# Two layer norms of a graph and expert kernel: the first scaled by ScalarE, the second by VectorE two tiles per item

## The edit

Four things change. ScalarE scales `x0` of the next group, as rstd * x + shift, between its two copies of the high part of `y2`; GpSimd makes shift = -mean * rstd with one more small multiply behind the inverse root. VectorE keeps the scaling of `z`, with two tiles in each of the items 5 to 8 (before: 2, 3 and 3 in the items 6, 7 and 8), first those of one batch, then those of the other, and each batch is announced by itself to TensorE. The statistics of `x1` move out of the items 1 and 2 into the second Horner product, each tile's behind the sum of the next tile. The variance moves from item 3 to item 1. The mean is kept with its sign turned, so that the scaling adds it.

```diff
--- before.py
+++ after.py
@@ -108,6 +108,7 @@
         mv = sb("mv", [P, 2, 3, T])
         ve = sb("ve", [P, 2, T])
         rstd = sb("rstd", [P, 2, T])
+        shift = sb("shift", [P, T])
         zT = sb("zT", [P, 2, GB, N], F32R)
         zT_next = sb("zT_next", [P, 2, N], F32R)
         rt = sb("rt", [P, 6, T, E])
@@ -208,7 +209,7 @@
         H8_BANK = [4, 5, 6, 7]
         REP_ITEMS = [0, 2, 6, 8, 14]
         REP_BANK, REP_PE = [3, 7], 6
-        Z_ITEM = 11
+        Z_SCALE, Z_ITEM = 5, 11
         UP_BANK, SUM_BANK = [4, 5, 6], [0, 1]
         X0_BANK, X0_SETUP = [0, 5], [6, 7]
         CREP_BANK, FR_BANK, V2_BANK = [1, 2, 3], [2, 0, 7], 2
@@ -330,6 +331,9 @@
             def inverse_root(n, g):
                 pool.wait_ge(ln_ve[n], g + 1)
                 nc.gpsimd.tensor_tensor(rstd[:, n, :], ve[:, n, :], nhalf[:, :], ALU.pow).then_inc(ln_rstd[n], 1)
+                if n == 0:
+                    pool.wait_ge(ln_rstd[0], 2 * g + 1)
+                    nc.gpsimd.tensor_tensor(shift[:, :], mv[:, 0, 0, :], rstd[:, 0, :], ALU.mult).then_inc(ln_rstd[0], 1)
 
             def low_x0(g):
                 for b in range(GB):
@@ -339,7 +343,7 @@
 
             def residual(h):
 
-                pool.wait_ge(z_ready, h + 1)
+                pool.wait_ge(z_ready, GB * h + GB)
                 pool.wait_ge(out_add, 1 + GB * h)
                 nc.gpsimd.tensor_tensor(res, x1, z, ALU.add).then_inc(res_ready, 1)
 
@@ -380,6 +384,13 @@
 
             act.wait_ge(cols_ready, 1)
             nc.scalar.activation(node[:, 0, :], cols[:, A_COL:A_COL + NT], ACT.Exp, scale=-1.0).then_inc(sig_exp, 1)
+
+            def scale_x0(g):
+                act.wait_ge(ln_rstd[0], 2 * g + 2)
+                for t in range(T):
+                    last = nc.scalar.activation(x0[:, t // GB, t % GB, :], xn[:, t // GB, t % GB, :], ACT.Identity,
+                                                bias=shift[:, t:t + 1], scale=rstd[:, 0, t:t + 1])
+                last.then_inc(x0_ready, 1)
 
             def high_x0(g):
                 act.wait_ge(x0_ready, g + 1)
@@ -501,6 +512,8 @@
                     high(y2s[:, 0, 2 * p:2 * p + 2], Q[:, 2, 2 * p:2 * p + 2]).then_inc(y2_hi, 1)
                     if p == 0 and not first:
                         copy_comb(g - 1)
+                    if p == 0 and not final:
+                        scale_x0(g + 1)
                 if not final:
                     high_x0(g + 1)
                 for t in range(NT):
@@ -551,28 +564,34 @@
                 v.tensor_tensor(mv[:, n, 0, :], mean_e, mean_o, ALU.add).then_inc(ln_own[n], 1)
                 dve.wait_ge(ln_own[n], LN_OWN * g + T + 1)
                 v.tensor_tensor(mv[:, n, 1, :], mv[:, n, 1, :], mv[:, n, 1, :], ALU.mult)
-                v.tensor_scalar(mv[:, n, 0, :], mv[:, n, 0, :], 0.5, None, ALU.mult)
+                v.tensor_scalar(mv[:, n, 0, :], mv[:, n, 0, :], -0.5, None, ALU.mult)
                 v.tensor_scalar(mv[:, n, 2, :], mv[:, n, 2, :], 1.0 / D, EPS, ALU.mult, ALU.add).then_inc(ln_own[n], 1)
                 dve.wait_ge(ln_own[n], LN_OWN * g + T + 2)
                 v.scalar_tensor_tensor(out=ve[:, n, :], in0=mv[:, n, 1, :], scalar=0.25, in1=mv[:, n, 2, :],
                                        op0=ALU.mult, op1=ALU.add).then_inc(ln_ve[n], 1)
 
-            def ln_scale(n, dst, src, t):
-                return v.tensor_scalar(dst[:, t // GB, t % GB, :], src[:, t // GB, t % GB, :],
-                                       mv[:, n, 0, t:t + 1], rstd[:, n, t:t + 1], ALU.subtract, ALU.mult)
-
             def norm_x_stats(g, b):
                 dve.wait_ge(x_in[b], 16 * g + 16)
                 for t in range(NT):
                     ln_stats(0, g, xn, t * GB + b)
 
-            def norm_x_scale(g, part, parts):
-                if part == 0:
-                    dve.wait_ge(ln_rstd[0], g + 1)
-                for t in range(T * part // parts, T * (part + 1) // parts):
-                    last = ln_scale(0, x0, xn, t)
-                if part == parts - 1:
-                    last.then_inc(x0_ready, 1)
+            def normalise(n, dst, src, t):
+                return v.tensor_scalar(dst[:, t // GB, t % GB, :], src[:, t // GB, t % GB, :],
+                                       mv[:, n, 0, t:t + 1], rstd[:, n, t:t + 1], ALU.add, ALU.mult)
+
+            def scale_first_x0():
+                dve.wait_ge(ln_rstd[0], 1)
+                for t in range(T):
+                    last = normalise(0, x0, xn, t)
+                last.then_inc(x0_ready, 1)
+
+            def scale_z(g, b, half):
+                if b == 0 and half == 0:
+                    dve.wait_ge(ln_rstd[1], g + 1)
+                for t in (2 * half, 2 * half + 1):
+                    last = normalise(1, z, x1, GB * t + b)
+                if half == 1:
+                    last.then_inc(z_ready, 1)
 
 
             own = [0]
@@ -625,7 +644,7 @@
             for t in range(NT):
                 diagonal(t)
             v.tensor_copy(pick[:, :], ident[0:GB * V, 0:C])
-            norm_x_scale(0, 0, 1)
+            scale_first_x0()
             low_lt(0, [0])
             for b in range(GB):
                 dve.wait_ge(x0_hi, b + 1)
@@ -805,23 +824,6 @@
                 dve.wait_ge(sc_hi, ITEMS * h + i + 1)
                 low(scs[:, i % RING, 1, :], scaled[:, i % 3, :], scs[:, i % RING, 0, :]).then_inc(sc_lo, 1)
 
-            def norm_x1(g, part):
-
-                if part in (1, 2):
-                    if part == 1:
-                        dve.wait_ge(x1_add, NT * g + NT)
-                    for t in range(4 * part - 4, 4 * part):
-                        ln_stats(1, g, x1, t)
-                elif part == 3:
-                    ln_var(1, g)
-                elif 6 <= part < 9:
-                    if part == 6:
-                        dve.wait_ge(ln_rstd[1], g + 1)
-                    for t in range(T * (part - 6) // 3, T * (part - 5) // 3):
-                        last = ln_scale(1, z, x1, t)
-                    if part == 8:
-                        last.then_inc(z_ready, 1)
-
             def experts(h, g=None, more=False):
 
 
@@ -829,8 +831,10 @@
                     scale_item(h, i, g is None and i < REP_PE)
                     if i >= 1:
                         item_low(h, i - 1)
-                    if g is not None:
-                        norm_x1(g, i)
+                    if i == 1 and g is not None:
+                        ln_var(1, g)
+                    if Z_SCALE <= i < Z_SCALE + 4 and g is not None:
+                        scale_z(g, (i - Z_SCALE) // 2, (i - Z_SCALE) % 2)
                     if i in (Z_ITEM + 1, Z_ITEM + 2) and g is not None:
                         low_z(g, i - Z_ITEM - 1)
                 item_low(h, ITEMS - 1)
@@ -876,8 +880,6 @@
                         route_on(g - 1, 2 + i)
                     if not final and i == 2:
                         ln_var(0, g + 1)
-                    if not final and i >= 4:
-                        norm_x_scale(g + 1, i - 4, 4)
                     if i == T - 3:
                         low_y2(0)
                 low_y2(1)
@@ -895,21 +897,26 @@
                     if t >= 1:
                         low_y1(t - 1)
                 low_y1(NT - 1)
+                def x1_stats(t):
+                    dve.wait_ge(x1_add, NT * g + t + 1)
+                    for b in range(GB):
+                        ln_stats(1, g, x1, GB * t + b)
+
                 dve.wait_ge(xq_ready, g + 1)
                 for t in range(NT):
                     dve.wait_ge(h8_mm, NT * g + t + 1)
                     v.tensor_tensor(x1[:, t], bank[H8_BANK[t]][:, 0:W].rearrange("p (b c) -> p b c", c=D),
                                     Q[:, 0, t], ALU.add).then_inc(x1_add, 1)
-                    if first:
-                        dve.wait_ge(x1_add, NT * g + t + 1)
-                        for tb in (2 * t, 2 * t + 1):
-                            ln_stats(1, g, x1, tb)
+                    if t >= 1:
+                        x1_stats(t - 1)
+                x1_stats(NT - 1)
                 if first:
-                    norm_x1(g, 3)
+                    ln_var(1, g)
                     for b in range(GB):
                         low_x0t(g + 1, b)
-                    for part in range(6, 9):
-                        norm_x1(g, part)
+                    for b in range(GB):
+                        for half in range(2):
+                            scale_z(g, b, half)
                     for k in range(2):
                         low_gt(g + 1, k, k)
                     for b in range(GB):
@@ -1070,7 +1077,7 @@
                 last.then_inc(ct_mm, 1)
 
             def transpose_z(g, b):
-                pe.wait_ge(z_ready, g + 1)
+                pe.wait_ge(z_ready, GB * g + b + 1)
                 for t in range(NT):
                     last = pe.transpose(bank[ZT_BANK[b]][:, t * P:(t + 1) * P], z[:, t, b, :], ident[:, :])
                 last.then_inc(zt_mm, 1)
```

## The computation

```python
# x: (16, 512, 128), adj: (512, 512); 8 experts, the best 2 of each token
x = x + gnn(layernorm(x))        # 8 Euler steps
x = x + moe(layernorm(x))        # z = layernorm(x) are the tokens

def layernorm(x, eps=1e-5):
    return (x - mean(x)) / sqrt(var(x) + eps)

def gnn(x0):
    h = x0 @ fc_w.T + fc_b
    for _ in range(8):
        ax = adj @ h             # per batch
        f = alph * 0.5 * (ax - h) + h @ w_eff - h + x0
        h = h + f / 8
    return h

def moe(z):
    out = z
    for e in range(8):
        out = out + combine[:, e:e + 1] * (gelu(z @ w1[e] + b1[e]) @ w2[e] + b2[e])
    return out
```

## The kernel as it stood

| what | value |
|---|---|
| time, median of 3 runs | 604.12 us (604.06 to 604.66) |
| profiled execution: its time, its span | 604.2 us, 602.0 us |
| granted TensorE clock, mean | 0.992 |
| PE busy | 556.9 us, 93% |
| DVE busy | 462.5 us, 77% |
| ACT busy | 289.9 us, 48% |
| POOL busy | 97.0 us, 16% |
| ACT, copy of a 128x512 high part from `Q` (L379) | 632 ns each |
| POOL, inverse root of 128x8 (L332) | 1848 ns each |
| DVE, scaling of one 128x128 tile of `x0` (L561), 130 to 270 us | 601 ns each |
| DVE, scaling of one 128x128 tile of `z` (L561), 130 to 270 us | 336 ns each |

### Profiler output for the unedited kernel

The page is one execution under the profiler, slowest core; times in us unless marked ns, Lnnn a source line. Parts: engine busy times, 40 slices in busy tenths (PEclk is TensorE's granted clock), DMA queues, the critical chain, the costliest instruction groups (busy, mean ns, idle before and its releaser), DMA issues.

```text
span 602.0 us, 9379 instructions
## 1 busy us (share of the span) xinstructions
PE 556.9 (93%) x3023; PEld 477.7 (79%) x3023; DVE 462.5 (77%) x1186; ACT 289.9 (48%) x477; POOL 97.0 (16%) x59
## 2 busy tenths in 40 slices
PE   3999999898999899998999899998999899998797
PEld 2778998886898688986899688986899688986575
DVE  5799776779676995779676995779676994579785
ACT  4422122268423772268423782268423782158674
POOL 2330221401113101401113101401113101101100
PEclk9999999999999999999999999999999999999989
DMA  6100010260104500360103500260103400250141
GB/s 186 36 0 1 0 36 1 102 211 5 35 3 142 172 17 17 95 213 8 35 2 139 174 17 17 97 202 16 35 2 139 139 17 19 100 182 0 41 172 36
DMA packets 25758, 43.14 MB, mean 72 GB/s; under 512 B 1462, under 2 KB 20236, under 8 KB 23820
## 3 DMA queue, kind: packets, MB, share of 16 engines
q1 hardware_dynamic: 25740, 42.91, 21.3%
HBM read 38.45 MB, written 4.46 MB: 71 GB/s over the span
## 4 chain that ended last, share of the span: by engine, by line
PE 68%; DVE 21%; issue 7%; ACT 3%; DMA 1%; SPq 0%; DVEq 0%; ACTq 0%
PE bank L935 20%; PE bank L937 20%; PE bank L936 20%; DVE scs L539 7%; DVE work L800 4%; PE bank L1061 2%; DVE bn L543 2%; DVE scr L561 2%; DVE x L561 2%; PE bank L954 1%; PE bank L1075 1%; PE bank L1081 1%; ACT scs L379 1%; ACT work L476 1%; DMA work<-in_adj_dram 1%
## 5 line engine op out<-in xcount | busy, mean ns | idle before, releaser
L379 ACT ACTIVATE scs<-work 128x512 fp32r<-128x512 f32 (+1 forms) x129 | 82.8, 642 | 36.3 <-DVE work L800 35.4
L476 ACT ACTIVATE work<-bank,cols 128x512 f32<-128x512 f32 x128 | 87.0, 680 | 27.2 <-PE bank L937 27.1
L539 DVE TENSOR_TENSOR scs<-work,scs 128x512 fp32r<-128x512 f32 x128 | 87.3, 682 | 1.3
L800 DVE TENSOR_TENSOR work<-work,GT 128x512 f32<-128x512 f32 x90 | 60.9, 681 | 8.4 <-ACT work L476 7.9
L935 PE MATMUL bank<-M,GT 128*128 128x384 f32 x192 | 65.7, 342 | 0.1
L936 PE MATMUL bank<-M,GT 128*128 128x384 f32 x192 | 65.0, 339 | 0.0
L937 PE MATMUL bank<-M,GT 128*128 128x384 f32 x192 | 65.0, 338 | 0.0
L539 DVE TENSOR_TENSOR GT<-bank,GT 128x512 fp32r<-128x512 f32 x48 | 32.2, 687 | 42.4 <-ACT GT L379 42.4
L332 POOL TENSOR_TENSOR rstd<-ve,nhalf 128x8 f32<-128x8 f32 x16 | 29.6, 1848 | 213.8 <-DVE ve L557 213.8
L379 ACT ACTIVATE GT<-bank 128x512 fp32r<-128x512 f32 x48 | 27.7, 594 | 67.8 <-PE bank L937 63.6
L935 PE MATMUL bank<-scs,w2s 128*128 128x512 f32 x128 | 53.2, 416 | 5.2 <-DVE scs L539 5.2
(11 more groups left out here) (187 smaller groups left out, 1331.3 us busy)
## 6 DMA issues: line engine op xcount, KB each, us to landing
GT<-comb_rows SPq DMA_DIRECT2D x8, 1536.0 KB, 7.0
Q<-comb_rows SPq DMA_DIRECT2D x16, 512.0 KB, 6.0
GT<-comb_rows SPq DMA_DIRECT2D x7, 1024.0 KB, 6.3
xn<-in_x_dram SPq DMA_DIRECT2D x16, 256.0 KB, 7.7
out_dram<-outs SPq DMA_DIRECT2D x16, 256.0 KB, 2.2
GT<-comb_rows SPq DMA_DIRECT2D x7, 512.0 KB, 4.3
work<-in_adj_dram SPq DMA_DIRECT2D x4, 256.0 KB, 5.1
Q<-in_L_ffn_w_dram SPq DMA_DIRECT2D x2, 512.0 KB, 5.7
```

The lines of the kernel that those rows point to most:

```text
L379: return nc.scalar.activation(dst, src, ACT.Copy)
L476: nc.scalar.activation(hid[:, i % 2, :], bank[UP_BANK[i % 3]][:, :], ACT.Gelu, bias=cols[:, B1_COL + e:B1_COL + e + 1]).then_inc(gelu_done, 1)
L539: return v.tensor_tensor(dst, src, hi.bitcast(FP32), ALU.subtract)
L800: v.tensor_tensor(scaled[:, i % 3, :], hid[:, i % 2, :], bank[REP_BANK[i % 2]][:, :] if by_pe else rep(i), ALU.mult).then_inc(sc_ready, 1)
```

## Measured

Change in run time: -1.6%.

The kernel after took 593.79 us (median of 4 runs, 593.41 to 596.35) against 604.39 us: a ratio of 0.9838, interval 0.9814 to 0.9862. It is 10.6 us faster; 18 us had been forecast.

What follows compares the result with a forecast made beforehand. TensorE was taken to bound the kernel, standing still about 25 us for VectorE. 604.1 - 6.3 (second Horner product) - 11.9 (experts) = 585.9 us; predicted 586.0 us, range 582 to 591.

Steps and rivals of the forecast that it cites:

- the larger of the two terms of the sum: Experts: two blocks of four statistics leave VectorE's gapless run, saving 1.7 us in each of seven groups, 11.9 us.
- the smaller term: Second Horner product: TensorE's 1.0 us wait for y2's second half goes in seven iterations, 7 us, counted as 6.3.
- A sum of all waits (25 us): Whole span: if TensorE did not wait again before the logits, all 25 us would go, giving 579 us.
- The first failed step: Second Horner product: scaling on ScalarE ends the y2 subtraction about 1.8 us earlier, removing TensorE's 1.0 us wait; 6.3 us counted.
- The rival: Waits-filled experiment: denser TensorE makes the chip lower the clock; half-clock stretches stay or increase, 594 to 597 us; no chance given.
- the feared table loads: ScalarE's Identity needs table loads before and after, 1.28 us each; with GpSimd's 2 us multiply, 610 us; slower 0.03.
- The prediction's own bound: ScalarE, second Horner product: eight scalings at most 0.63 us each fit before its copy, even after 2 us on GpSimd.

## Looking back

### Why the prediction was wrong

The forecast was 586.0 us; the kernel took 593.8 us, 10.6 us less than before instead of 18. The direction and, nearly, the larger of the two terms of the sum were right; the smaller term was about twice too large, and a cost was not in the sum at all.

**The main cause of the measured gain: the statistics of x1 left the chain that bounds.** Moving the statistics of x1 out of VectorE's gapless chain in the experts into its idle time in the second Horner product was priced at 1.7 us a group, with TensorE to wait ahead of the logits instead of ahead of the z transposes. The stretch from VectorE's last sum of x1 to the logits fell from 23.80 to 22.20 us, 1.6 us a group or 11.2 us in seven, and the new wait of 0.82 us stands ahead of the logits. The priced 1.7 us counted two blocks of four statistics at 0.86 us each; the operation behind such a block starts 0.78 us after it, which makes 1.56 us, and VectorE's gapless run up to the last low part of z fell by 1.54 us (21.54 to 20.00 us). A sum of all waits (25 us) would have been far off: what the chain gave is what VectorE, which bounds it, saved. This is read from the rows; no run put the statistics alone back.

**The first failed step: with the scaling of x0 on ScalarE, the subtraction of y2's second half was to end 1.8 us earlier and TensorE's whole wait of 1.0 us for it to go (6.3 us).** The prediction blamed the 2.68 us of VectorE's last pair of x0 scalings on GpSimd's sum beside it, and then moved the next VectorE operation into that same place at its undisturbed 0.68 us. It took 2.32 us there, and ended 3.58 us behind the start of the last Q sum instead of 3.76. TensorE still waited 0.95 us; the stretch from VectorE's last sum of the products Q to its first sum of y1 became 0.18 us shorter, and the next one, to its first sum of x1, 0.28 us, 3.2 us in seven groups instead of 6.3. With GpSimd's sum made to follow the subtraction, the same subtraction took 0.69 us, the wait was gone and the stretch fell from 4.64 to 3.40 us.

The size of this term is less sure than its mechanism. With the scaling alone put back on VectorE the two stretches grew by 2.7 us in seven groups, but the kernel took 599.19 us, 5.4 us more; one more fall of the clock accounts for 1.6 us of it, and the rest isn't told apart from the spread between runs. Nor is all of the 0.28 us the scaling's: in the last group, where neither kernel has x0 to scale, that stretch fell as well, from 5.83 to 5.63 us, with TensorE's 128x256 matmuls of y2 starting 0.113 us apart instead of 0.118. Why they did is not shown.

The trace of the kernel before held the answer. Its last group has no x0 to scale, and there the subtraction stands alone beside GpSimd's sum; timeline of VectorE and of GpSimd:

```profile
522.10 2.39 DVE L539 TENSOR_TENSOR scs<-Q,scs 128x512 fp32r<-128x512 f32 x1 [0.70 <-ACT scs L379]
```

```profile
521.55 2.39 POOL L361 TENSOR_TENSOR Q<-Q,xg 128x1024 f32<-128x1024 f32 x1 [18.22 <-DVE Q L874]
```

Its stretch from the last Q sum to the first y1 sum was 4.72 us against 4.82 in the groups with scaling: the gain to be had was 0.1 us, readable beforehand. Not every VectorE operation is held: while GpSimd made its low parts of x0, a sum of a PSUM bank and an SBUF tile took its usual 0.42 us, and a 128x256 subtraction of two SBUF tiles in the same stretch took 0.60 us instead of 0.42. The Trainium skill, "GPSIMD Engine Reference", section "Specifications", says that GpSimd shares its SBUF interfaces with VectorE and contends with it where a VectorE instruction has two SBUF inputs or runs in a 2-port mode. The subtractions and the sum from PSUM agree with it; in which mode the scalings ran no row here shows.

**The missing term: the clock, 4.7 us in the profiled run.** In the profiled run after the change the granted clock stood at the 1.2 GHz level for some 3.4 us behind the logits in the groups 2, 4 and 6, and each time the way from the logits to the next Q took 21.23 us instead of 19.67: 3 x 1.56 = 4.7 us. Its other three runs had a lower mean clock (0.983, 0.977 and 0.983, against 0.988), so it was low for longer in them, though two of them took no longer (593.41 and 593.49 us, against 594.08). In the kernel before the clock stayed at 2.4 GHz in all these groups; its 1.71 us wait stood 6.8 us ahead of the output transposes, which with the logits and the first x0 transposes filled 2.8 us without a gap. The change took that wait away and put 1.15 us of waits (0.33 and 0.82) right into those transposes and logits, so that over four microseconds TensorE was busy for 2.85 us, mostly with small matmuls. With the two waits filled by five unused 128x512 matmuls in each of the groups 1 to 6 the kernel fell to 588.85 us, although it did more work; and with GpSimd's sum and low parts of x0 made to start later in both kernels, filling took the time from 591.0 to 580.4 us. The rival, that the chip slows a denser TensorE, fell with that: the densest of the kernels, busy for 64.4 of 64.5 us a group, kept its full clock in every one of the groups 1 to 6. The waits are not the whole condition: the same four microseconds did not lower the clock in group 1, 3 or 5, and in the profiled run with the waits filled it still fell behind one of two stretches that were both busy for 4.68 of 4.80 us. So something beside the kernel's own timing has a part in it; no run here isolates that. The Trainium skill, "TensorE: Matmul & The Clock Gate", section "What's actually happening", says that a monitor of the array's activity sets the clock to half or full, and that it runs free of the kernel's start. The two levels agree with these rows; the second would fit falls in only some of equal groups, but no run here tests it.

**What was right.** ScalarE had the room: eight scalings took 3.20 us and ended 1.5 us before its next copy; GpSimd's extra multiply took 0.20 us, and the feared table loads did not come. The prediction's own bound would not have shown this: eight at 0.63 us make 5.0 us, while ScalarE stood idle for 4.64 us ahead of that copy in the kernel before. They fit because one took 0.40 us and the multiply far less than the 2 us allowed.

Put together: 604.1 - 3.2 - 11.2 + 4.7 = 594.4 us, against the measured 593.8 us. That it comes so near is in part luck: two differences of the profiled runs that the sum leaves out nearly cancel, a start 1.15 us later and 1.4 us less in the last group, where the clock fell for 3.4 us instead of 6.8. With GpSimd's passes later and the waits filled it took 580.4 us; the terms at full clock give 604.1 - 3.2 - 11.2 - 8 x 1.24 = 579.8 us.

What stays open: how the spread between the runs of one kernel (up to 6 us with the waits left in place) divides over the groups, since only one run of each was profiled.

### What to carry to other kernels

Where a row is long because another engine runs beside it, ask what comes into that place when the row is taken out: here the delay belonged to the place and was handed to the next operation, and moving the other engine's pass gave 1.24 us a group where moving the victim gave 0.18. Read the first and the last iteration, which often lack just the work that a change will remove. A wait that moves from among large matmuls to transposes and other small matmuls may not move for free: sum up TensorE's thin stretch around the new place, and fill or split it if the granted clock falls behind it.

### What the runs showed of the hardware

- A 128x512 VectorE subtraction with both inputs in SBUF took 0.68 us alone and 2.32 to 2.39 us when started beside a 128x1024 GpSimd sum of 2.39 us; it ended 0.55 us behind that sum, as if it had waited for its end. A pair of 128x128 scalings took 0.60 us alone and 2.67 to 2.68 us there. GpSimd's sum was not lengthened (2.39 to 2.43 us in all of them), but its two low parts of x0, begun beside the end of the held subtraction, took 2.98 us instead of 2.53 to 2.55.
- Not every GpSimd operation does this: beside the inverse root of 128x8 (2.12 us in the kernel after) a 128x512 subtraction with both inputs in SBUF took its usual 0.69 us; and a 128x256 sum of a PSUM bank and an SBUF tile took its usual 0.42 us beside GpSimd's low parts of x0.
- The granted clock fell from 2.4 to 1.2 GHz with no idle time of TensorE longer than 0.82 us near it, behind four microseconds in which it was busy for 2.85 us, mostly with transposes and the logits' 16-column matmuls; with the waits filled (4.68 of 4.80 us busy) it was rarer and still came. Each fall of some 3.4 us cost 1.56 to 1.6 us.
- Five matmuls in each of six groups, whose product nobody reads, placed into waits that were there anyway, made the kernel 4.9 us faster, and 10.6 us faster where the stretch was otherwise the same but GpSimd ran later.
